# Moving the edge control and the weight splits ahead of the k/v stage, and running the neighbour sum one step ahead of the dense layers

### Which function is being tuned?

```python
xn = layernorm(x)
# neighbour sum, then two dense layers
agg = segment_sum(xn[src], dst, 6250)
g = relu(((1 + eps) * xn + agg) @ W1 + b1) @ W2 + b2
# linear attention over all nodes, 8 heads of 32, f(z) = elu(z) + 1
q, k, v = f(xn @ wq + bq), f(xn @ wk + bk), xn @ wv + bv
kv, k_sum = einsum('lhd,lhe->hde', k, v), k.sum(0)
a = (q @ kv) / (q @ k_sum + 1e-6) @ wo + bo
x = x + g + a
# mixture of 8 experts, the 2 best of each token
t = layernorm(x)
for e in range(8):
    x_moe += combine[:, e] * (gelu(t @ w1[e] + b1[e]) @ w2[e] + b2[e])
out = x + t + x_moe
```

### What does the change do?

The loads of the destinations come behind the loads of all node rows; the edge control is computed after the layernorm scales of the last groups, and its lookup of rows on GpSimd and its round trip through HBM are placed later. The means and variances of all tiles get their own columns. The first two expert weights are loaded before the normalized rows are stored, each store waits for its place in the k/v stage, and the indices of tiles 2 and 3 are loaded between the stores. A weight split becomes three hooks, "hi" (ScalarE), "lo" (VectorE, two tiles later) and "load" (of the weight after next, three tiles later). In the main loop stage "a" runs one step ahead instead of two; as steps 0 and 1 are still summed beside the k/v stage, step 0 of the main loop sums nothing.

```diff
@@ -196,7 +196,7 @@
         ltab = ring32[:, ltab0:ltab0 + 2 * LB * D].bitcast(F16).rearrange("p (b t h c) -> p b t h c", b=2, t=LB, h=2)
 
         lstat = sb("lstat", [P, TILES, 6])
-        lmv = sb("lmv", [P, LN_MOST, 2])
+        lmv = sb("lmv", [P, TILES, 2])
         lv = sb("lv", [P, LN_MOST])
         lt = sb("lt", [P, LN_MOST])
         lrs = sb("lrs", [P, TILES])
@@ -350,8 +350,9 @@
                        "out", "ln2", "tok", "tokT", "toksplit", "router", "weigh"),
                  "m": ("combT", "combcopy", "bias2", "accbias", "l1", "gelu", "l2", "add", "store")}
         STAGE = {key: stage for stage, keys in STAGE.items() for key in keys}
-        AHEAD = {"a": 2, "p": 1, "g": 0, "m": -1}
+        AHEAD = {"a": 1, "p": 1, "g": 0, "m": -1}
         LOOP_FROM = 2
+        BESIDE_STEPS = 2
         TURNS = (STEPS - 1 - AHEAD["a"] - LOOP_FROM) // 2
 
         def main_program(eng, stage_fn):
@@ -361,8 +362,9 @@
                     key, *arg = name.split()
                     ahead = AHEAD[STAGE[key]]
                     s = n + ahead
-                    if not (isinstance(n, int) and not 0 <= s < STEPS):
-                        stage_fn(key, s, [int(n) for n in arg], (u + ahead) % 2)
+                    if isinstance(n, int) and not (BESIDE_STEPS if STAGE[key] == "a" else 0) <= s < STEPS:
+                        continue
+                    stage_fn(key, s, [int(n) for n in arg], (u + ahead) % 2)
 
             for n in range(LOOP_FROM):
                 step(n, n % 2)
@@ -382,14 +384,13 @@
 
 
         EARLY_W = 3
-        BESIDE = {1: ["w 3 0"], 3: ["w 3 1"]}
-        for n in range(EARLY_W + 1, len(weights)):
-            freed = LB * (n - EARLY_W)
+        BESIDE = {6: ["loadxa 0", "hot 0 0"], 13: ["agg 0 0"], 14: ["hot 0 1"], 23: ["agg 0 1", "loadxa 1"],
+                  24: ["hot 1 0"], 33: ["agg 1 0"], 34: ["hot 1 1"], 43: ["agg 1 1"]}
+        for n in range(EARLY_W, len(weights)):
             for i in range(2):
-                BESIDE.setdefault(min(freed + 2 * i, TILES - 1), []).append(f"w {n} {i}")
-        for j, names in {6: ["loadxa 0", "hot 0 0"], 13: ["agg 0 0"], 14: ["hot 0 1"], 23: ["agg 0 1", "loadxa 1"],
-                         24: ["hot 1 0"], 33: ["agg 1 0"], 34: ["hot 1 1"], 43: ["agg 1 1"]}.items():
-            BESIDE[j] = BESIDE.get(j, []) + names
+                at = max(1, LB * (n - EARLY_W)) + 2 * i
+                for key, j in (("hi", at), ("lo", at + 2)) + ((("load", at + 3),) if i == 1 else ()):
+                    BESIDE.setdefault(min(j, TILES - 1), []).append(f"{key} {n} {i}")
 
         def mix_program(eng, tile_fn, weight_fn, stage_fn):
 
@@ -397,8 +398,8 @@
                 for name in BESIDE.get(j, []):
                     key, *arg = name.split()
                     n = int(arg[0])
-                    if key == "w":
-                        weight_fn(n, int(arg[1]))
+                    if key in ("hi", "lo", "load"):
+                        weight_fn(key, n, int(arg[1]))
                     elif key == "loadxa":
                         stage_fn(key, n, [], n % 2)
                     else:
@@ -411,11 +412,11 @@
                 tile_fn(j, j % 2)
                 hook(j)
 
-        def pair_program(eng, tile_fn, start=0):
+        def pair_program(eng, tile_fn, start=0, loop_from=1):
 
             for u in range(start, 2):
                 tile_fn(u, 0, u)
-            with eng.Fori(1, TILES // 2) as r:
+            with eng.Fori(loop_from, TILES // 2) as r:
                 for u in range(2):
                     tile_fn(r * 2 + u, r, u)
             for tile in range(TILES // 2 * 2, TILES):
@@ -482,14 +483,14 @@
                 sp.dma_start(lx[:, cut_, :], ln_batch(x_d, 0)[:, cut_]).then_inc(s_lx[half], 16)
             sp.dma_start(ln_x(1), ln_batch(x_d, 1)).then_inc(s_lx[2], 16)
 
+            for b in range(2, LBATCHES):
+                sp.dma_start(ln_x(b), ln_batch(x_d, b)).then_inc(s_lx[b + 1], 16)
+
+            sp.wait_ge(s_lzero, 1)
+            sp.dma_start(ln_x(LBATCHES), ln_batch(x_d, LBATCHES)).then_inc(s_lx[LBATCHES + 1], 16)
             sp.dma_start(d_cur, dst_d[0:P * CHUNKS].rearrange("(p c) -> p c", p=P)).then_inc(s_dst, 16)
             sp.dma_start(d_next, dst_d[1:P * CHUNKS + 1].rearrange("(p c) -> p c", p=P)).then_inc(s_dst, 16)
             sp.dma_start(d_last, w["last_dst"].broadcast_to([TILES, CHUNKS])).then_inc(s_dst, 16)
-            for b in range(2, LBATCHES):
-                sp.dma_start(ln_x(b), ln_batch(x_d, b)).then_inc(s_lx[b + 1], 16)
-
-            sp.wait_ge(s_lzero, 1)
-            sp.dma_start(ln_x(LBATCHES), ln_batch(x_d, LBATCHES)).then_inc(s_lx[LBATCHES + 1], 16)
             load_w(0)
             for b in range(LBATCHES + 1):
 
@@ -502,7 +503,7 @@
                     load_w(1)
                 elif b == 2:
                     load_w(2)
-                elif b == 3:
+                elif b == 4:
 
                     sp.wait_ge(s_ctlchain, CTL_CHAIN)
                     sp.dma_start(ctl_d, ctl_i[0:TILES, :]).then_inc(s_ctlo, 16)
@@ -560,14 +561,16 @@
                 indices(tile, 0, tile)
             with sp.If(extra < 1):
                 table_complete()
+            load_w(EARLY_W)
+            load_w(EARLY_W + 1)
             sp.wait_ge(s_lxn, TILES)
             for b in range(LBATCHES + 1):
+                wait_tile(sp, s_mt, LB * b - LB // 2)
                 sp.dma_start(ln_batch(xn_d, b), ln_x(b)).then_inc(s_xst[b], 16)
-                if b == 1:
-                    load_w(EARLY_W)
-            load_w(EARLY_W + 1)
+                if b in (2, 3):
+                    indices(b, 1, b % 2)
             sp.dma_start(wo[:, :, :], w["wo"].rearrange("(k p) n -> p k n", p=P)).then_inc(s_wo, 16)
-            pair_program(sp, indices, 2)
+            pair_program(sp, indices, 2, 2)
 
 
         @block.gpsimd
@@ -614,7 +617,7 @@
 
             for tile in range(TILES):
                 table_lo(tile)
-                if tile == 2 * LB - 1:
+                if tile == 3 * LB + 2:
 
                     pool.wait_ge(s_ctlchain, CTL_CHUNKS)
                     for n in range(2):
@@ -622,7 +625,7 @@
                             out=d_row[:, n, :], out_offset=None, in_=dst_d[0:(CHUNKS + 1) * P].rearrange("(c p) -> c p", p=P),
                             in_offset=bass.IndirectOffsetOnAxis(ap=row_i[0:TILES, n:n + 1].bitcast(U32), axis=0),
                             bounds_check=CHUNKS, oob_is_err=False).then_inc(s_row[n], 16)
-                elif tile == 3 * LB - 1:
+                elif tile == 4 * LB - 1:
                     weight_lo(0)
                 elif tile == 5 * LB - 1:
                     weight_lo(1)
@@ -684,21 +687,22 @@
                 for hi, whole in parts(n, 0):
                     act.activation(hi, whole, ACT.Copy).then_inc(s_whi, 1)
 
-            def weight_beside(n, i):
-
-                act.wait_ge(s_wload[n % 2], 16 * loaded_pieces(n))
-                if n > EARLY_W and i == 0:
-
-                    b = n - EARLY_W - 1
-                    act.wait_ge(s_mt, ln_tiles(b))
-                    act.wait_ge(s_xst[b], 16)
-                hi, whole = parts(n, 0)[i]
-                act.activation(hi, whole, ACT.Copy).then_inc(s_whi, 1)
-                if EARLY_W < n < len(weights) - 1 and i == 0:
-
-                    act.wait_ge(s_wlo2, PIECES[n] - PIECES[EARLY_W])
-                    for source, to in staged(n + 1):
-                        act.dma_start(to, source).then_inc(s_wload[(n + 1) % 2], 16)
+            def weight_beside(key, n, i):
+
+                if key == "hi":
+                    act.wait_ge(s_wload[n % 2], 16 * loaded_pieces(n))
+                    if n > EARLY_W and i == 0:
+
+                        b = n - EARLY_W - 1
+                        act.wait_ge(s_mt, ln_tiles(b))
+                        act.wait_ge(s_xst[b], 16)
+                    hi, whole = parts(n, 0)[i]
+                    act.activation(hi, whole, ACT.Copy).then_inc(s_whi, 1)
+                elif key == "load" and n + 2 < len(weights):
+
+                    act.wait_ge(s_wlo2, PIECES[n + 1] - PIECES[EARLY_W])
+                    for source, to in staged(n + 2):
+                        act.dma_start(to, source).then_inc(s_wload[n % 2], 16)
 
             def table_hi(tile):
                 t, b = tile % LB, tile // LB
@@ -715,7 +719,7 @@
                                    bias=lnm[:, tile:tile + 1], scale=lrs[:, tile:tile + 1]).then_inc(s_lxn, 1)
                     if tile > first:
                         table_hi(tile - 1)
-                    if tile == 3 * LB - 2:
+                    if tile == 4 * LB - 2:
                         weight_hi(0)
                     elif tile == 5 * LB - 2:
                         weight_hi(1)
@@ -1093,7 +1097,7 @@
             pe.wait_ge(s_lxn, TILES)
             transposes_mix(0, 0)
             transposes_mix(1, 1)
-            mix_program(pe, mix_tile, lambda n, i: None, stage)
```

(22 more changed lines are left out.)

### What did one profiled run look like?

The page is one execution under the profiler, slowest core; times in us unless marked ns, Lnnn a source line. Parts: engine busy times, 40 slices in busy tenths (PEclk is TensorE's granted clock), DMA queues, the critical chain, the costliest instruction groups (busy, mean ns, idle before and its releaser), DMA issues.

```text
span 1375.9 us, 27204 instructions
## 1 busy us (share of the span) xinstructions
PE 1188.5 (86%) x8447; PEld 1035.5 (75%) x8447; DVE 937.8 (68%) x3259; ACT 705.4 (51%) x1462; POOL 885.5 (64%) x958
## 2 busy tenths in 40 slices
PE   0037989698999999989999899999999999999997
PEld 0026767477878888878888788888887888888887
DVE  5415564576875787768777677777677875787664
ACT  2555555255455545554556355654464454545554
POOL 2567665277777777777777777777777777771000
PEclk9998999799999999999999999999999999999999
DMA  8258333244444444444444444444444444441000
GB/s 276 87 186 292 114 115 106 66 129 124 125 130 130 133 123 130 134 125 125 127 138 127 121 129 135 131 127 122 136 128 128 127 129 130 128 128 48 20 12 12
DMA packets 109904, 169.69 MB, mean 123 GB/s; under 512 B 31369, under 2 KB 81271, under 8 KB 109814
## 3 DMA queue, kind: packets, MB, share of 16 engines
q0 software_dynamic: 42400, 115.71, 29.4%
q10 hardware_dynamic: 31120, 29.30, 6.9%
q1 hardware_dynamic: 36294, 23.75, 5.8%
HBM read 149.49 MB, written 19.20 MB: 123 GB/s over the span
## 4 chain that ended last, share of the span: by engine, by line
POOL 45%; PE 21%; issue 19%; DVE 5%; DMA 4%; ACT 3%; SPq 2%; POOLq 0%; ACTq 0%; DVEq 0%
POOL ring L633 44%; PE bank L948 6%; PE bank L961 5%; PE bank L882 4%; PE bank L915 4%; PE bank L925 1%; SPq L565 1%; ACT lx L714 1%; DMA stage_w<-in_we 1%; DMA lx<-in_x 1%; DVE lstat L1232 1%; DMA ring<-table_scratch,idx_stage 1%; ACT ring L709 1%; DVE onehot L1269 1%; PE bank L974 1%
## 5 line engine op out<-in xcount | busy, mean ns | idle before, releaser
L633 POOL DMA_INDIRECT ring<-table_scratch,idx_stage x882 | 842.2, 955 | 317.3 <-issue 273.0
L961 PE MATMUL bank<-we,wkv 128*128 128x256 f32 (+1 forms) x2352 | 338.4, 294 | 9.0 <-DVE wkv L1337 6.1
L961 PEld LDWEIGHTS bank<-we,wkv 128*128 128x128 f32 (+1 forms) x2352 | 305.2, 194 | 25.9 <-ACT wkv L781 7.9
L948 PE MATMUL bank<-tokT,we 128*128 128x256 f32 (+1 forms) x2400 | 319.9, 284 | 0.0
L948 PEld LDWEIGHTS bank<-tokT,we 128*128 128x128 f32 x2400 | 299.0, 191 | 0.0
L882 PE MATMUL bank<-ring,onehot 128*128 128x512 f16 x882 | 218.3, 386 | 30.8 <-DMA ring<-table_scratch,idx_stage 21.1
L1337 DVE TENSOR_TENSOR wkv<-bank,wkv 128x512 fp32r<-128x512 f32 (+1 forms) x200 | 135.2, 676 | 136.3 <-ACT wkv L781 136.3
L775 ACT ACTIVATE bank<-bank,be 128x256 f32<-128x256 f32 (+1 forms) x400 | 160.3, 439 | 75.9 <-PE bank L948 75.3
L1378 DVE SCALAR_TENSOR_TENSOR area<-bank,comb,area 128x256 f32<-128x256 f32 (+1 forms) x392 | 168.8, 471 | 13.2 <-PE bank L961 12.7
L1269 DVE TENSOR_SCALAR onehot<-iota_h,dst_rel 128x128 f16<-128x128 f16 x882 | 159.9, 277 | 3.5
L882 PEld LDWEIGHTS bank<-ring,onehot 128*128 128x128 f16 x882 | 76.3, 99 | 113.0 <-issue 32.9
(11 more groups left out here) (149 smaller groups left out, 1519.9 us busy)
## 6 DMA issues: line engine op xcount, KB each, us to landing
ring<-table_scratch,idx_stage POOLq DMA_INDIRECT x882
area<-xn_scratch ACTq DMA_DIRECT2D x48, 256.0 KB
table_scratch<-ring SPq DMA_DIRECT2D x6, 1024.0 KB, 4.8
xn_scratch<-lx SPq DMA_DIRECT2D x6, 1024.0 KB, 13.4
area<-in_x ACTq DMA_DIRECT2D x24, 256.0 KB
out<-area ACTq DMA_DIRECT2D x24, 256.0 KB
lx<-in_x SPq DMA_DIRECT2D x5, 1024.0 KB, 14.2
stage_w<-in_we ACTq DMA_DIRECT2D x12, 256.0 KB, 3.1
```

The lines of the kernel that those rows point to most:

```text
L633: pool.indirect_dma_start(out=ring[:, u, j, :].bitcast(F32), out_offset=None, in_=table_d.bitcast(F32), in_offset=bass.IndirectOffsetOnAxi ...
L948: last = pe.matmul(tokens(halves(bank_), s)[:, half], weight[:, wp, k, half * P:(half + 1) * P], tokens(act_parts[:, ap], s)[:, k], start= ...
L961: last = pe.matmul(halves(bank_)[0:r, t, :], act_parts[:, ap, k, t * P:t * P + r], weight[:, wp, k, :], start=n == 0, stop=n == len(pairs) ...
```

### How long did it take before?

| | |
|---|---|
| median of three runs | 1377.39 us (1374.81 to 1380.11) |
| profiled execution, own time | 1377.74 us |
| its span in the trace, mean granted clock | 1375.9 us, 0.965 |
| busy PE / weight loads / DVE / ACT / POOL | 86% / 75% / 68% / 51% / 64% |
| chain that ended last, by engine | POOL 45%, PE 21%, issue 19%, DVE 5%, DMA 4% |
| 25 to 75 us: PE busy | 0 of 50 us |
| 75 to 250 us: PE busy | 134.2 of 175 us |
| 600 to 900 us: PE busy, POOL busy, POOL instructions (all gathers) | 287.0, 227.1 us, 240 |
| 1250 us to the end: PE busy, POOL busy | 110.6, 0 us |

### Faster or slower?

Change in run time: -2.6%.

The changed kernel takes 1343.01 us (median of three, 1338.05 to 1345.64) against 1377.39 us: ratio 0.9744, 95% interval 0.9690 to 0.9798, so 34.4 us, about 2.5%, faster. The profiled execution has a span of 1340.9 us, 35.0 us shorter than before, at a mean granted clock of 0.971 against 0.965.

The account below looks back on a forecast made before the run. Gathers were taken to bound the kernel from about 280 us to their last issue at 1245.2 us. 1377 less 41 gave about 1336 us, TensorE's earlier loop and fewer waits 1340; predicted 1338 us, range 1315 to 1360.

Parts of the forecast that it names:

- the 41 us for the step that no longer follows the last gather: Main loop's end: one step fewer follows the last gather, taking 41 us off 1377 us.
- the later first sum: Start of main loop: the ring stays full until the fifth tile is summed, in step 1 instead of step 0.
- the stream to start some 10 us later: Start of main loop: with step 0 short, the continuous gather stream starts within about 10 us of before.
- the edge control: Layernorm: no longer sits between the groups, but its result comes about as late as before; counted for nothing.
- The 40.8 us: Main loop's end: length of the last step without sums, from 1239.50 to 1280.26 us.
- Expert weights behind the row stores: k/v stage: three weight waits of 10.1, 10.4 and 4.2 us go, some 25 us, not directly off the end.
- The second of the three: k/v stage: a wait of 10.4 us for expert weights, to be taken away.
- the third: k/v stage: a wait of 4.2 us for expert weights, to be taken away.
- Step 0 without sums or experts: Main loop's first step: short, an estimated 30 to 35 us.
- The feared wait: Transposes opening a step: 2 us lost in each of 23 steps, stream 15 us later, 1397 us; slower 0.06.
- its 21.1 us of waits for gathers: TensorE between 600 and 900 us: 14 waits, 21.1 us in all, some of which it would lose.

### Why the time came out near the forecast, and the forecast credited the wrong part

**The main cause.** The kernel is faster because its main loop starts earlier: the loop's first dense product moved from 254.8 to 216.6 us, 38.2 us, and from there to the end both kernels need nearly the same, 1121.1 us before and 1124.3 us after. Of the 38.2 us, 9.5 are an earlier start of the k/v stage (82.7 to 73.1 us) and 28.6 a shorter stage (172.1 to 143.5 us). The reordering ahead of the loop does it without help: with the loop's old order put back the changed kernel took 1340.4 us (ratio 0.9719, 0.9691 to 0.9747), as fast as the change within the intervals. The loop's new order alone in the old kernel took 1382.5 us (ratio 1.0022, 0.9999 to 1.0045).

**The step that failed: the 41 us for the step that no longer follows the last gather.** The forecast took 1377 us less 41 us, for running the neighbour sum one step ahead instead of two, and let the earlier loop only make up for the later first sum (its 25 us, it said, would not come off the end directly). As numbers of the two traces both terms hold: 90.2 us follow the last gather instead of 130.7, and the gathers resume at 273.7 us instead of 273.1 after their long wait. As causes they don't. What is taken off the tail is put ahead of the stream: with the new order alone in the old kernel the gathers resumed 37.2 us later and 40.5 us less followed them. Gathers and dense work run at one pace (36 gathers in about 45 us, a step in about 45 us), so shifting one against the other by a step moves the step without gathers from the tail to the head. No step is removed: from the first product of step 0 to that of step 24, the last dense one, the old kernel took 1065.1 us (254.8 to 1319.9) and the new one 1068.3 (216.6 to 1284.8). Nor does step 0 get shorter by losing its sums. It took 31.4 us with the sums of two tiles in the old kernel (254.8 to 286.2) and 31.7 without them in the new one (216.6 to 248.3): TensorE was busy for 25.4 and 20.8 us of them, but without the sums it waited longer for other engines, 11.0 instead of 6.1 us, and its granted clock was 0.61 instead of 0.82. Timeline of the old kernel, the first product of step 1:

```profile
286.15 1.67 PE L948 MATMUL bank<-xT,wq 128*128 128x256 f32 x12 [0.59 <-issue]
```

The forecast set the cost of the later sum against the gain of the k/v stage and kept the saving at the tail; in truth saving and cost nearly cancel, and the 38 us of the earlier loop remain. That the total came out near the measured time is luck. The forecast also allowed the stream to start some 10 us later and left that out of its sum, and the edge control, which it counted as nothing, more than covered it. What the loop's start gains does come off the end: with only the weight loads, the splits, the row stores and the early indices reordered in the old kernel, the loop began 21.0 us earlier and the kernel was 22.1 us faster. The 40.8 us themselves were misread in a small way: that step still sums the last tile, and the step after it, without sums, took 39.6 us.

**Expert weights behind the row stores: right in kind, 25 us forecast, made up differently.** The forecast added a 10.1, a 10.4 and a 4.2 us wait. The pauses of TensorE before its k^T v sums fell by 18.3 us, from 28.9 to 10.6. The second of the three was hardly a pause: the chain shows the weight's DMA with 10.4 us, but TensorE went on with other tiles meanwhile and stood 2.9 us behind it. At the third, the end of the stage, it stood 6.5 us and still stands 3.6. Timeline of TensorE in the old kernel, the first matmuls behind that wait:

```profile
128.17 0.71 PE L925 MATMUL bank<-area 128*128 128x129 f32 x4 [2.85 <-DVE area L1326]
```

A piece of the chain is the length of that work, not the idle time of the engine that waits. The forecast left out TensorE's clock, most of the rest of the stage's gain. Windows of the two kernels over their k/v stages; the columns are busy time and instructions of TensorE, its weight loads, VectorE, ScalarE and GpSimd, then the granted clock, the DMA share and GB/s:

```profile
82.00:255.00 173.00, 136.91 (x675) 107.86 (x676) 87.52 (x260) 83.14 (x221) 109.50 (x115) 0.88 0.51 159
```

```profile
73.00:217.00 144.00, 128.37 (x676) 101.75 (x677) 87.53 (x259) 81.89 (x215) 92.59 (x95) 0.95 0.57 173
```

The same matmuls took 136.9 us at a granted clock of 0.88 and 128.4 us at 0.95, 8.5 us less. After the first pause of 10.3 us in the old kernel, with a granted clock of 0.76 between 100 and 125 us (a mean over its two levels, 1.2 and 2.4 GHz), a group of six projection matmuls took 2.9 us, and 1.65 us later on; this pause is paid a second time in slow matmuls. Timeline of the old kernel, the first group behind the pause and one of the later ones:

```profile
107.30 2.91 PE L915 MATMUL bank<-wkv,xT 128*128 128x512 f32 x6
...
113.70 1.65 PE L915 MATMUL bank<-wkv,xT 128*128 128x512 f32 x6
```

The Trainium skill, "TensorE: Matmul & The Clock Gate", shows under "Loop structure matters more than you think" a loop with a long DMA wait between every matmul as one in which the array drops to its lower clock. The trace agrees for a single long pause, with 2.9 against 1.65 us. Not every pause had that price: behind one of 3.5 us, with only the loads of the first two expert weights moved ahead of the row stores, a group of six took 1.64 us. Moving only these two loads gave 13.7 us (1366.7 us, ratio 0.9900, 0.9879 to 0.9922), all that was reordered for the weights 22.1 us (1356.7 us, ratio 0.9834, 0.9808 to 0.9859), each against the old kernel measured beside it.

**Edge control: counted as nothing, worth 13.7 us alone** (with only its part moved in the old kernel 1365.0 us, ratio 0.9907, 0.9878 to 0.9936). The forecast saw that it would no longer sit between the layernorm groups, but looked only at when its result is ready. VectorE stood in it: waiting 12.2 us for the looked-up rows, with the scales of the next 16 tiles behind that wait in its program. Timeline of VectorE in the old kernel:

```profile
45.51 0.28 DVE L1197 TENSOR_SCALAR ring<-ring,cs 49x128 f32<-49x128 int32 x1 [12.18 <-DMA ring<-in_dst,row_i]
```

ScalarE normalizes with these scales. Timelines of ScalarE at the third group's first tile, before and after:

```profile
54.63 1.09 ACT L714 ACTIVATE lx<-lx,lnm,lrs 128x256 f32<-128x256 f32 x2 [15.76 <-DVE lnm L1243]
```

```profile
38.95 1.09 ACT L718 ACTIVATE lx<-lx,lnm,lrs 128x256 f32<-128x256 f32 x2 [3.60 <-DVE lnm L1247]
```

ScalarE waited 15.8 us for the scales (released by lnm) and now 3.6 us; the k/v stage began at 73.1 instead of 82.7 us. In the chain of the new kernel it is now GpSimd that ends last ahead of it, with a weight split until 72.0 us. The result of the control, too, came earlier and not about as late as before (71.0 instead of 78.8 us), and with it the first gather (78.9 instead of 93.9 us). The control's and the weights' reordering, each alone, add up, 13.7 + 22.1 = 35.8 us against 38.4 us for both together.

**What held, and what did not.** Step 0 without sums or experts took 31.7 us, forecast 30 to 35, but not because the sums were missing, as they cost no time there. The gathers resumed within 10 us of before, as forecast. The feared wait, the transposes that need a sum finished just before, cost little or nothing: with the new order alone the old kernel took 1122.2 us from the loop's first product on, 1121.1 us without it. That TensorE would lose some of its 21.1 us of waits for gathers did not come true; they were 22.6 us.

**What stays open.** What holds the loop at 1121 to 1125 us is not shown: in the old kernel GpSimd issues gathers with gaps of about 0.3 us from 273 us to the last one, and TensorE is over 95% busy between 600 and 900 us. No run shortened either alone. Nor was the smaller rest of the weights' reordering, 8 us, divided among later stores, spread splits and early indices.

### What carries over to other kernels?

When a pipelined loop changes how far one stage runs ahead, count both ends: what follows the last transfer and how late the stream starts; in a loop whose two sides run at one pace, as here, the two cancelled. Look too at whether a step leaves the loop or is only emptied. What shortened this kernel was an earlier first step, so look in the prologue for an engine that waits in program order for something nobody needs yet (a lookup, a load behind stores) while the next engine's input stands behind that wait. To price such a wait, take the idle time of the engine on the path from its own rows, not the length of the DMA in the chain, and look in the rows behind it for what a lower clock adds.

### What did the runs show of the hardware?

Issuing the row stores was itself slow: in the kernel before, SyncE spent 5.7, 3.6 and 3.5 us on issuing the last three of the seven (two of 1 MB and one of 0.1 MB) while others were under way, so the weights behind them were issued late as well as delivered late. In the kernel after, where the stores are spread over the k/v stage, each of the seven issues took 0.3 to 0.5 us. The four weight loads took a median of 9.3 us from issue to landing, 3.5 us in the kernel after, and 3.4 us with only these two weights' loads moved ahead of the stores. Chain of the kernel before over 90 to 130 us (line 565 issues the row stores, line 478 the weights):

```profile
99.21 5.65 SPq L565
...
104.91 3.56 SPq L565
...
108.50 3.54 SPq L565
...
112.09 3.19 SPq L478
```

The Trainium skill, "DMA: Bandwidth & Descriptors", says under "Queues, rings and completion order" that on each DMA engine the descriptors of one queue are consumed in ring order. The loads that sped up from 9.3 to 3.4 us once they were issued ahead of the stores agree with that; no run tells it apart from the stores' bytes taking up the DMA engines beside them.
